# Three of 64 composing units moved out of a state-space scan to behind the routing's inverse map

## What was changed

19 units stand among the scan's matmuls, one at every 3.7 steps on average, where 22 stood at every 3.3; five units stand behind the inverse map, where two stood. Units 46 to 48 are loaded by SyncE behind the stores of all five groups of scaled rows, and scaled by ScalarE behind the last group's scaling. Two units are still loaded behind the third group's stores and scaled behind the fourth group's scaling; they are now units 44 and 45. The load of ScalarE's function table stands ahead of the copies of the third pass instead of behind them.

```diff
-UNIT_K = {4 + 33 * i // 10: i for i in range(22)}
+UNIT_K = {4 + 37 * i // 10: i for i in range(19)}
...
         Q.plan(("inv", 0), (sem("slots_known"), 2))
         step("inv", 0)
-        plan_units(2)
+        plan_units(5)
         assert unit[0] == BRIDGE
...
                 if g == 2:
-                    for i in range(IN_SCAN + PSLOTS + 2, BRIDGE):
+                    for i in range(IN_SCAN + PSLOTS + 2, BRIDGE - 3):
                         load_unit(i)
+            for i in range(BRIDGE - 3, BRIDGE):
+                load_unit(i)
             sp.wait_ge(sem("blocks_known"), 1)
             sp.wait_ge(sem("x_stored"), 16 * SLOTS * len(GROUPS))
             load_w13(1)
...
                 if g == 3:
-                    for i in range(IN_SCAN + PSLOTS + 2, BRIDGE):
+                    for i in range(IN_SCAN + PSLOTS + 2, BRIDGE - 3):
                         scale_unit(i)
+            for i in range(BRIDGE - 3, BRIDGE):
+                scale_unit(i)
+            act.preload_act_table_set("silu_and_others")
             keep_comp(2)
-            act.preload_act_table_set("silu_and_others")
```

## What the kernel has to compute

```python
# layer 0, state-space block: a scan over the tokens, 16 states a channel
def step(h, inp):
    a, bt, uu = inp
    h_new = a * h + bt * uu[..., None]
    return (h_new, h_new)
...
y = jnp.einsum('bln,blen->ble', C_proj, h)
y_gated = (y + u * D) * jax.nn.silu(z)
return y_gated @ W_out.T

# layer 0, experts: the two best of 8 for each token
topv, topi = jax.lax.top_k(logits, S)
w = jax.nn.softmax(topv, axis=-1)
xs = X[:, :, None, :] * w[..., None]
for e in range(E):
    h = jax.nn.silu(xs @ W1[e]) * (xs @ W3[e])
    y = h @ W2[e]
    out = out + jnp.where((topi == e)[..., None], y, 0.0).sum(axis=2)

# layer 1, feed-forward: its weights are composed from 32 of 64 low-rank primitives
vals, idx = jax.lax.top_k(logits, TOP_K)
w = jax.nn.softmax(vals / TEMPERATURE)
W = jnp.einsum('k,kir,kro->io', w, A[idx], B[idx])      # for W1 and for W2
h = jax.nn.gelu(x @ W1)
return h @ W2
```

## Where the time went without the edit

| | us | share of the span |
|---|---|---|
| median of 3 runs | 1541.22 | |
| the profiled execution, its own time | 1539.13 | |
| its span | 1537.3 | |
| TensorE busy (matmul) | 1449.4 | 94% |
| VectorE busy | 772.4 | 50% |
| ScalarE busy | 491.9 | 32% |
| GpSimd busy | 461.4 | 30% |

### Its profile

The page is one execution under the profiler, slowest core; times in us unless marked ns, Lnnn a source line. Parts: engine busy times, 40 slices in busy tenths (PEclk is TensorE's granted clock), DMA queues, the critical chain, the costliest instruction groups (busy, mean ns, idle before and its releaser), DMA issues.

```text
span 1537.3 us, 22006 instructions
## 1 busy us (share of the span) xinstructions
PE 1449.4 (94%) x7828; PEld 1067.7 (69%) x7828; DVE 772.4 (50%) x1671; ACT 491.9 (32%) x996; POOL 461.4 (30%) x453
## 2 busy tenths in 40 slices
PE   6999999988999999999999998999989998998997
PEld 5534455677999999999997555577875444665664
DVE  4969998882111111111116777012576655888832
ACT  1366665542111111121212643211330004655421
POOL 1449887801212111121205301000320001633255
PEclk9999999999999999999999999999999999999899
DMA  6345564546357465410503001000100002000024
GB/s 203 113 112 149 136 139 119 125 170 237 139 180 283 126 211 199 162 53 24 192 12 123 0 1 62 29 0 0 56 1 0 1 1 82 1 1 22 22 72 158
DMA packets 56880, 142.78 MB, mean 93 GB/s; under 512 B 9618, under 2 KB 35506, under 8 KB 49858
## 3 DMA queue, kind: packets, MB, share of 16 engines
q1 hardware_dynamic: 50194, 125.48, 25.7%
q0 software_dynamic: 5760, 15.74, 3.3%
q10 hardware_dynamic: 816, 0.14, 0.0%
HBM read 203.71 MB, written 16.26 MB: 143 GB/s over the span
## 4 chain that ended last, share of the span: by engine, by line
PE 74%; DVE 15%; ACT 3%; issue 3%; DMA 2%; POOL 2%; ACTq 0%; SPq 0%; POOLq 0%; DVEq 0%
PE psum L842 44%; PE psum L1162 8%; PE psum L874 6%; PE psum L937 5%; PE psum L1076 3%; DVE work L1938 2%; DVE work L2083 2%; DVE sq L1618 2%; DVE work L2082 2%; PE psum L852 1%; DVE bst L1585 1%; POOL y_rows L2258 1%; DVE work L2091 1%; PE psum L1201 1%; PE psum L1192 1%
## 5 line engine op out<-in xcount | busy, mean ns | idle before, releaser
L842 PE MATMUL psum<-work 128*128 128x128 f32 (+3 forms) x3400 | 470.8, 300 | 11.5 <-DMA tokb<-in_tokb 9.3
L842 PEld LDWEIGHTS psum<-work 128*128 128x128 f32 x3400 | 440.9, 193 | 28.8 <-DMA tokb<-in_tokb 9.3
L2007 DVE TENSOR_TENSOR work<-sq,psum 128x512 f32<-128x512 f32 x82 | 56.3, 687 | 392.7 <-PE psum L842 392.7
L2173 POOL TENSOR_TENSOR work<-work,w_late 128x408 f32<-128x408 f32 (+1 forms) x160 | 163.5, 1056 | 33.6 <-DVE work L1938 24.5
L2135 POOL TENSOR_TENSOR rs<-rs,power 128x4 f32<-128x4 f32 (+3 forms) x40 | 44.3, 1110 | 417.3 <-DVE rs L1592 411.1
L1938 DVE TENSOR_TENSOR_SCAN work<-psum,work 128x414 f32<-128x414 f32 (+1 forms) x160 | 157.9, 1050 | 6.4 <-issue 5.0
L1162 PE MATMUL psum<-w_late,xn 128*128 128x512 f32 x352 | 151.9, 592 | 0.0
L2193 POOL DMA_INDIRECT y_rows<-sq,row_of x41 | 40.4, 986 | 359.9 <-ACT sq L1256 359.9
L937 PE MATMUL psum<-work,xn 128*128 128x408 f32 (+1 forms) x320 | 129.0, 541 | 7.2 <-POOL work L2173 6.4
L1162 PEld LDWEIGHTS psum<-w_late,xn 128*128 128x128 f32 x352 | 66.6, 190 | 81.8 <-issue 76.3
L1378 ACT ACTIVATE psum<-work,a_neg 128x408 f32<-128x408 f32 (+1 forms) x160 | 99.7, 625 | 67.2 <-DVE work L1938 66.2
(11 more groups left out here) (289 smaller groups left out, 1973.4 us busy)
## 6 DMA issues: line engine op xcount, KB each, us to landing
work<-in_W SPq DMA_DIRECT2D x123, 1024.0 KB
w_attn<-in_unit SPq DMA_DIRECT2D x96, 192.0 KB, 3.0
w_late<-c_rows SPq DMA_DIRECT2D x48, 204.0 KB, 3.6
w_late<-c_rows SPq DMA_DIRECT2D x32, 238.0 KB, 3.5
work<-y_rows SPq DMA_DIRECT2D x11, 512.0 KB, 6.9
work<-in_unit SPq DMA_DIRECT2D x22, 192.0 KB, 4.9
x_rows<-work SPq DMA_DIRECT2D x8, 512.0 KB, 3.1
w_late<-in_we SPq DMA_DIRECT2D x2, 2048.0 KB, 7.9
```

Of the source, the lines that this page charges most:

```text
L842: mm = pe.matmul(dst, lhs(k), rhs(k), start=(k == 0), stop=(k == parts - 1))
L2007: dve.tensor_tensor(hm[:, j % 2, 4 * q:4 * q + 4, :].rearrange("p k n -> p (k n)"), sa[:, i % 2], A.at(("e3", j, q)), ALU.mult).then_inc(s ...
L2173: pool.tensor_tensor(seqs(ym[:, g % YRING, 0:ntok(c)]), f[:, :, 1:SEQ + 1], seqs(cbr[:, k % CRING, 0:ntok(c)]), ALU.mult).then_inc(sem("y_ ...
```

## A guess before measuring

VectorE was taken to pace the scan with TensorE trailing, TensorE to be nearly gapless in the expert loop. A 4.3 us bill less 1.0 from the drain left 3.3 us; forecast 1544.3 us, range 1541.5 to 1546.7.

## On the chip

Change in run time: +0.17%.

The changed kernel took 1545.63 us (median of 20 runs, 1540.98 to 1549.82); the kernel before, on the same chips in the same rounds, 1543.09 us (20 runs, 1540.80 to 1545.84). The ratio is 1.0017, with a 95% interval from 1.0009 to 1.0025: 2.6 us slower, between 1.4 and 3.9.

The account below looks back on a forecast made before the run.

Parts of the forecast that it names:

- drain: At the scan's end VectorE waits 2.76 us while TensorE finishes its backlog; fewer units let the output projection start 1.0 us earlier.
- the bill: Behind the inverse map, three more units loaded, scaled and composed in line delay the expert products by 4.3 us.
- The time and the side: Whole kernel: 1544.3 us, range 1541.5 to 1546.7; chances faster 0.10, within 0.2% 0.40, slower 0.50.
- The place of the bill: Behind the last store: six loads, scale, unit, two evictions and copy delay the first transposes; nothing hides it or gives it back.
- The size of the bill: Expert products start at about 369.6 instead of 365.36, 4.3 us later; each unit about 1.8 us.
- That is the whole gain: In the scan, only the drain reaches the path, about 1.0 us; TensorE time freed is mostly behind VectorE already.
- The way out: Not slower, about 1541.5 us, if six loads issue and land faster, gathers land early and the drain returns 2 us.
- The sum: Whole kernel: 4.3 us later behind the inverse map, less 1.0 from the drain, gives 3.3 us.

## Looking back

### Why the prediction came out as it did

The main cause of the measured 2.6 us is a serial line behind the last row store: three units are loaded, scaled, composed and evicted there before TensorE may transpose the first gathered rows. It costs 5.0 and 3.2 us in two traces of the changed kernel, and a scan that is 2.2 us shorter with a drain 0.7 us shorter gives 2.9 back. With the loads and scalings of the three units taken out and their matmuls left in, the kernel ran 4.2 us faster than before (ratio 0.9973) and 5.7 us below the changed kernel in the same rounds; between the traces of these two the stretch behind the scan differs by 5.3 us. With the 22 units left in the scan and three more added behind the stores, it ran 5.9 us slower (1.0038). The wait for the loads and scalings makes the bill, not TensorE's work: without them the same five units took 8.80 us in one piece, hidden behind the gather.

Point by point:

- *The time and the side.* 1544.3 us with a range of 1541.5 to 1546.7 was forecast, slower; 1545.63 was measured, and the ratio's 0.17% is slower beyond its interval. It lies in the band within 0.2%, which had the smaller chance of the two (0.40 against 0.50 for slower).
- *The place of the bill* held. Six loads behind the last store, then a scale, the unit, two evictions and a copy stood in line ahead of the first block, and TensorE, without a gap in the expert blocks, did not give it back there. The last of six loads was estimated to land 60.2 us behind the scan's last eviction (at 365.7, where the kernel before had that eviction end at 305.52); its scaling began 60.6 and 60.4 us behind it in the two traces.
- *The size of the bill*, 4.3 us, is 5.0 in the first trace and 3.2 in the second, by the end of the first block's products; their start, which the prediction reckoned with, came 6.4 and 4.6 us later, counted from the same eviction. Two things about the clock are missing in it. A unit was put at 1.8 us behind its scaling, and in the first trace the last two together took 5.57 us, mostly at half clock, so that the last one ended 3.6 us behind its scaling (in the second it took 1.99). The first of the three, 3.13 and 3.66 us at half clock behind an idle gap, cost nothing: in both traces it had ended when the second was scaled. And the half clock also lay in the kernel before, on the first block's products (8.79 us); the late units take it off them (7.38), 1.4 us that the prediction did not count.
- *"That is the whole gain"*, 1.0 us from the drain, is the step that failed. The drain gave 0.7, since the last eviction starts 1.05 us behind GpSimd's last product (303.15 to 304.20) and not 0.7. The scan itself became 2.2 us shorter: 190.5 to 190.6 us in all four traces of kernels with 19 units in the scan, 192.65 and 192.73 in the two with 22. The prediction let VectorE set the pace of the scan and counted no wait of VectorE but the last. But TensorE was the fuller engine: from the first scan operation to the last eviction it was busy for 188.95 of 196.77 us before and 185.64 of 193.84 after, VectorE for 183.33 and 182.95. And there are other waits. What VectorE waited for in the scan, between 120 and 302 us (operation, releaser, total, times, longest), before:

```profile
DVE work L1938 <- issue: 5.0, 2, 4.8
DVE h L1633 <- PE psum L874: 2.9, 3, 1.2
DVE work L1952 <- PE psum L937: 0.5, 1, 0.5
DVE work L1938 <- ACT psum L1378: 0.3, 1, 0.3
```

and after:

```profile
DVE work L1942 <- ACT psum L1380: 4.2, 1, 4.2
DVE h L1637 <- PE psum L876: 2.5, 2, 1.5
DVE work L1942 <- POOL work L2177: 0.3, 1, 0.3
DVE work L1942 <- issue: 0.2, 1, 0.2
```

The waits fall from 8.7 to 7.2 us, which is 1.5 of the 2.2; the rest is spread and was not settled. Of the 1.5, 0.9 us are waits for TensorE's output projections and sums (L1633, L1952), which come later with more units in the line. The longest wait, which gives most of the other 0.6, has a detour. Once in the scan, ScalarE copies the finished second pass out of PSUM, and for that it waits for TensorE to finish the pass's last unit. Before (ScalarE and VectorE in the timeline):

```profile
247.15 1.08 ACT L1256 ACTIVATE w_late<-psum 128x512 f32<-128x512 f32 x2 [4.58 <-PE psum L1076]
...
249.64 1.02 DVE L1938 TENSOR_TENSOR_SCAN work<-psum,work 128x414 f32<-128x414 f32 x1 [4.79 <-issue]
```

and after, at the same copy, which now comes six steps later:

```profile
261.11 1.08 ACT L1258 ACTIVATE w_late<-psum 128x512 f32<-128x512 f32 x2 [3.68 <-PE psum L1078]
...
262.78 2.84 DVE L1942 TENSOR_TENSOR_SCAN work<-psum,work 128x414 f32<-128x414 f32 x3 [4.17 <-ACT psum L1380]
```

The decays for the next steps stand behind that copy in ScalarE's line, so the scan stops with it, for 4.79 us before and 4.17 after. The Trainium skill's page "PSUM — Partial Sum Buffer" (Engine vs sequencer instructions) calls ScalarE's queue "strict FIFO"; these rows agree. The profile of before puts this wait down to "issue", and the prediction passed over it. So even where VectorE waits for nothing of TensorE's itself, TensorE's backlog reaches the scan, by way of ScalarE.

- *The way out*, about 1541.5 us if the loads were faster and the drain gave 2 us, did not come: the six loads took 6.62 us to issue, and the drain gave 0.7.
- *The sum.* The gain was 2.9 and not 1.0, the bill 5.0 or 3.2 and not 4.3. By the two traces the change costs 2.0 or 0.3 us; the times say 1.4 to 3.9 us in the larger measurement of the changed kernel (20 runs) and -0.9 to 3.2 in the smaller (12 runs). What the times show beyond these stretches, if anything, is not placed. In the first trace the two errors partly cancel; in the second they add up. So it is in part luck that the times moved by 2.6 us where the forecast was 3.1 above the 1541.22 it started from. (Its steps add up to 369.5 and 1544.5, not 369.6 and 1544.3, which changes nothing here.)

### What to carry to other kernels

Work moved out of a full stage into an idle one is free only if its data are there when the idle time comes: three units cost nothing in the gap behind the inverse map when nothing had to be loaded for them, but loaded behind the last store they stood in line ahead of the next stage. Before a stage is called ahead of another engine, each long wait in it should be followed, those put down to "issue" too; a copy in a strict line can hand one engine's backlog to a third. A difference of 0.2% is found by comparing stretches over more than one trace, not spans.

### What the runs showed of the hardware that was not expected

The same two units in the same place took 5.57 us in one execution of the changed kernel and 1.99 us each in another. In both, TensorE had been idle for 3.4 us ahead of the unit before them, which ran at half clock (3.13 and 3.66 us); the full clock came back behind one unit in the second execution, and only within the third in the first. Keeping TensorE busy with idle products through the gaps held each unit at 1.99 us and did not shorten the kernel measurably (1.0016 times the kernel before, against 1.0008 for the changed kernel without them, with overlapping intervals).

SyncE took 6.62 us to issue six loads of 192 KB each (384 KB a unit) whose addresses come from a register, 1.2 us from the start of one to the next, where loads from fixed addresses followed each other about every 0.5 us in the kernel before (359.43, 359.92, 360.45). That the register makes the difference is likely but was not tested alone. For a short chain of loads this pace sets when the last one starts. It does not set alone when that one has landed: its scaling began 3.9 and 4.2 us after its issue began, with the 16 DMA engines busy throughout (shares of 0.97 and 1.03, 247 and 272 GB/s).
